# Group norm of the second block in two parts, six banks for centred sums, and a table load ahead of the last copy

**Profiler page.** One profiled execution on the slowest core, in us unless ns is written; L12 is line 12 of the kernel. 1 busy time (PEld: TensorE's weight loads), 2 busy tenths in 40 slices (PEclk: granted clock), 3 DMA queues, 4 the chain that ended last, 5 costly groups with the idle time before them and its releaser, 6 DMA issues.

```text
span 378.0 us, 15737 instructions
## 1 busy us (share of the span) xinstructions
PE 326.2 (86%) x6968; PEld 209.4 (55%) x6968; DVE 268.6 (71%) x451; ACT 225.4 (60%) x429; POOL 139.9 (37%) x117
## 2 busy tenths in 40 slices
PE   4957989989999999999999999998743999539984
PEld 3822447666676776777676677665411444215553
DVE  1863368877888887888887898875386799957232
ACT  1342377766676775777766767844241987854263
POOL 2004446546546545546456466434084000000000
PEclk9986799999999999999999999999885999958999
DMA  8400000000000000000000000000000000000113
GB/s 229 162 1 2 2 2 4 3 5 3 4 4 3 6 3 3 3 5 4 3 4 5 3 3 6 3 3 3 3 0 0 0 1 0 0 2 0 55 55 113
DMA packets 9106, 6.78 MB, mean 18 GB/s; under 512 B 464, under 2 KB 8784, under 8 KB 9040
## 3 DMA queue, kind: packets, MB, share of 16 engines
q1 hardware_dynamic: 8768, 5.65, 4.9%
q10 hardware_dynamic: 272, 0.13, 0.1%
HBM read 3.68 MB, written 2.10 MB: 15 GB/s over the span
## 4 chain that ended last, share of the span: by engine, by line
PE 73%; DVE 16%; ACT 4%; issue 4%; DMA 1%; POOL 0%; SPq 0%; DVEq 0%; ACTq 0%
PE st_both L722 16%; DVE rden L553 8%; PE num_den L801 6%; PE num_den L812 6%; PE bank L822 5%; PE bank L832 5%; PE st_both L735 4%; PE bank L893 4%; PE num_den L893 4%; PE bank L787 3%; PE st_both L885 3%; PE bank L780 3%; PE s_both L674 3%; PE s_both L885 3%; DVE arena L602 2%
## 5 line engine op out<-in xcount | busy, mean ns | idle before, releaser
L293 POOL TENSOR_TENSOR arena<-kT,mat 128x512 bf16<-128x512 f32 x64 | 65.3, 1041 | 114.0 <-ACT kT L362 114.0
L343 ACT ACTIVATE arena<-st_both 128x1024 f32<-128x1024 f32 x64 | 65.6, 1024 | 66.7 <-PE st_both L735 66.3
L546 DVE TENSOR_REDUCE neg_max<-s_both 128x16 bf16<-128x1024 f32 x64 | 78.4, 1224 | 31.4 <-PE s_both L706 30.7
L722 PE MATMUL st_both<-arena,kT 32*64 32x256 f32 x1024 | 73.7, 399 | 3.6 <-ACT arena L343 3.2
L553 DVE RECIPROCAL rden<-num_den 128x128 f32<-128x128 f32 x64 | 60.8, 953 | 21.4 <-PE num_den L812 20.1
L297 POOL TENSOR_TENSOR arena<-qT,mat 128x1024 f32<-128x1024 f32 x32 | 60.7, 1895 | 0.0
L801 PE MATMUL num_den<-arena 128*32 128x64 f32 x2048 | 41.9, 221 | 3.9 <-issue 1.8
L722 PEld LDWEIGHTS st_both<-arena,kT 32*64 32x64 f32 x1024 | 33.3, 134 | 14.9 <-ACT arena L343 4.4
L812 PE MATMUL num_den<-arena,mat 128*32 128x128 f32 x1024 | 41.0, 277 | 0.1
L801 PEld LDWEIGHTS num_den<-arena 128*32 128x32 f32 x2048 | 34.5, 110 | 8.3 <-DVE rden L553 5.9
L706 PE MATMUL s_both<-arena 32*64 32x256 bf16 x512 | 31.3, 281 | 1.6 <-DVE neg_max L546 0.9
(11 more groups left out here) (113 smaller groups left out, 513.2 us busy)
## 6 DMA issues: line engine op xcount, KB each, us to landing
gate<-x SPq DMA_DIRECT2D x8, 256.0 KB, 4.8
out<-o_sb SPq DMA_DIRECT2D x7, 256.0 KB, 2.3
mat<-mats SPq DMA_DIRECT2D x1, 739.0 KB, 6.1
th_raw<-bmats SPq DMA_DIRECT2D x1, 672.0 KB, 6.6
mat<-mats SPq DMA_DIRECT2D x1, 128.0 KB, 2.2
out<-o_sb SPq DMA_DIRECT2D x1, 128.0 KB, 1.9
out<-o_sb ACTq DMA_DIRECT2D x1, 128.0 KB, 2.3
vec<-vecs SPq DMA_DIRECT2D x1, 5.0 KB, 5.6
```

The source lines that it names most:

```text
L293: nc.gpsimd.tensor_tensor(kbd_v[l][:, :, half], by_head(kT[l])[:, :, half], head_only[:, :, half], ALU.mult).then_inc(k_bd[l], 1)
L343: act.activation(P_row[:, v], st_both[:], ACT.Exp).then_inc(exp_done[l], 1)
L546: nc.vector.tensor_reduce(neg_max[:, :, v * 2 * QH:(v + 1) * 2 * QH], s_both[:].rearrange("p s (c k) -> p s c k", k=WTOK), AX.X, ALU.max, ...
L722: mm(st_win[rows_of[i // 2], i % 2, par], kT[l][quad[i], at_w], qbd_v[l][quad[i], :, at_w], start=par == 0, stop=False)
```

**Starting point.**

| what | value |
|---|---|
| time, median of 3 runs | 377.71 us (376.78 to 378.06) |
| the profiled execution's own time | 380.42 us |
| its span | 378.0 us |
| PE busy | 326.2 us (86%) |
| DVE busy | 268.6 us (71%) |
| ACT busy | 225.4 us (60%) |
| POOL busy | 139.9 us (37%) |
| mean granted TensorE clock | 0.946 |

**Reference program.**

```python
def reference(x, ...):
    def _L0_conv_ref(x, w_qkv, b_qkv, w_o, b_o):      # windowed attention, then shifted windows
        m = x.shape[0]
        y = _mhsa(_window_partition(x), w_qkv, b_qkv, w_o, b_o, None)
        y = _window_reverse(y)
        ys = jnp.roll(y, shift=(-SH, -SW), axis=(1, 2))
        ...
        ys = _mhsa(_window_partition(ys), w_qkv, b_qkv, w_o, b_o, mask)
        ys = _window_reverse(ys)
        return jnp.roll(ys, shift=(SH, SW), axis=(1, 2))

    def _L1_conv_ref(x, Wi, bi, Wl, bl, Wg, bg, Wo, bo, gamma, beta, lower_bound):
        ...
        inp = jax.nn.silu(x @ Wi + bi)
        gate = jax.nn.silu(x @ Wg + bg)
        lam = lb + (1.0 - lb) * jax.nn.sigmoid(x @ Wl + bl)
        inp = (1.0 - lam) * inp
        hiddens = _bidir(inp, lam, 0) + _bidir(inp, lam, 1)   # linear scans, both ways, along two axes
        mu = jnp.mean(hiddens, axis=-1, keepdims=True)
        var = jnp.mean(jnp.square(hiddens - mu), axis=-1, keepdims=True)
        feat = (hiddens - mu) * jax.lax.rsqrt(var + 1e-05) * gamma + beta
        return feat * gate @ Wo + bo

    def _gn(v, G=32, eps=1e-05):
        B_, H_, W_, C_ = v.shape
        g = v.reshape(B_, H_, W_, G, C_ // G)
        m = jnp.mean(g, axis=(1, 2, 4), keepdims=True)
        s = jnp.var(g, axis=(1, 2, 4), keepdims=True)
        return ((g - m) / jnp.sqrt(s + eps)).reshape(v.shape)
    ...
    x = x + _L0_conv_ref(_gn(x), ...)
    x = x + _L1_conv_ref(_gn(x), ..., 0)
    return x
```

**Change tried.** The bias of the attention output is added to the residual x2 once, early on ACT, instead of being folded into statistics and shift. The second group norm is made in two calls: for 30 images in the slot of the last unit, and for the last two images behind it. The xn2 images are spread over DVE (7 and the last 2), POOL (9) and ACT (14). The memory of xn2 moves to the front of the arena. The residual by columns is copied by ACT between the gates. Centred sums get eight places in six banks, and the variance and the projection one bank each where each had two. On ACT, the table load and the first square stand ahead of the last copy of scan inputs, and on DVE the first normalization stands between the two halves of the last scans. Lines that only declare names and semaphores are left out of the diff.

```diff
@@ -106,6 +105,8 @@
         ARENA = SLOTS * SCANS + 2 * IMAGES * HALF_TOK
+        FIRST = slice(0, PAIRS - 1)
+        LAST = slice(PAIRS - 1, PAIRS)
         arena = sb("arena", [128, ARENA])
@@ -121,9 +122,10 @@
         at[0] = 0
+        xn2 = part(IMAGES * HALF_TOK)
         fwd_r, bwd_r = ([part(IMAGES * LEN_R) for _ in range(SLOTS)] for _ in range(2))
         fwd_b, bwd_b = ([part(SIDE * LEN_B) for _ in range(SLOTS)] for _ in range(2))
-        xn2, x2_cols = part(IMAGES * HALF_TOK), part(IMAGES * HALF_TOK)
+        x2_cols = part(IMAGES * HALF_TOK)
@@ -151,8 +153,8 @@
         q_ps, k_ps = bank[4][:, 0:TOK], bank[5][:, TOK:2 * TOK]
-        gate_ps, hc_ps = [b[:] for b in bank[0:4]], [b[:] for b in bank[4:8]]
-        var_ps, out_ps = gate_ps[0:2], gate_ps[2:4]
+        gate_ps, hc_ps = [b[:] for b in bank[0:4]], [bank[i][:] for i in (4, 5, 6, 7, 0, 1, 4, 5)]
+        out_ps, var_ps = gate_ps[2], gate_ps[3]
         y_ps, v_ps = bank[5][:, 0:TOK], bank[4][:, TOK:2 * TOK]
@@ -230,6 +233,10 @@
+        early = [n + g * PAIRS for n in range(PAIRS - 1) for g in range(2)]
+        xn2_dve_images, xn2_pool_images, xn2_act_images = early[0:7], early[7:16], early[16:]
+        of_pairs = lambda t, ns: t.rearrange("p (g n) -> p g n", g=2)[:, :, ns]
+
         def all_slots(slot):
@@ -299,11 +306,11 @@
-            pool.wait_ge(y_out[2], PAIRS * 4)
-            pool.wait_ge(prep_act, 5)
-            for k in range(COLS):
-                nc.gpsimd.tensor_scalar(x2_cols[:, k * CTOK:(k + 1) * CTOK].rearrange("p (b r) -> p b r", b=IMAGES),
-                                        x2_by_col[:, :, k], res_bias[:], None, ALU.add).then_inc(x2_cols_done, 1)
+            pool.wait_ge(prep, 14)
+            for b in xn2_pool_images:
+                cs = slice(b * HALF_TOK, (b + 1) * HALF_TOK)
+                nc.gpsimd.tensor_scalar(xn2[:, cs], x2[:, cs], rstd2[:, b:b + 1], shift2[:, b:b + 1],
+                                        ALU.mult, ALU.add).then_inc(xn2_pool, 1)
@@ -325,16 +332,16 @@
             act.activation(bo_full[:], bank[4][:, 0:1], ACT.Identity, bias=V["bo"]).then_inc(prep_act, 1)
-            act.wait_ge(prep_act, 4)
-            act.activation(res_bias[:], bo_full[:], ACT.Identity, bias=V["bout"]).then_inc(prep_act, 1)
-
-            act.wait_ge(prep, 7)
-            def reciprocal_std(rstd_n, n, calls):
-
-                act.activation(tmp[:, 1, 0:n], tmp[:, 2, 0:n], ACT.Ln, bias=gn_eps[:]).then_inc(std_done, 1)
+            act.wait_ge(prep, 6)
+            def reciprocal_std(log, var, rstd_n, calls):
+
+                act.activation(log, var, ACT.Ln, bias=gn_eps[:]).then_inc(std_done, 1)
                 act.wait_ge(std_done, 2 * calls + 1)
-                act.activation(rstd_n[:], tmp[:, 1, 0:n], ACT.Exp, scale=-0.5).then_inc(std_done, 1)
-            reciprocal_std(rstd1, PAIRS, 0)
+                act.activation(rstd_n, log, ACT.Exp, scale=-0.5).then_inc(std_done, 1)
+            reciprocal_std(tmp[:, 1, 0:PAIRS], tmp[:, 2, 0:PAIRS], rstd1[:], 0)
+
+            def reciprocal_std2(ns, calls):
+                reciprocal_std(of_pairs(tmp[:, 1, :], ns), of_pairs(tmp[:, 2, :], ns), of_pairs(rstd2[:], ns), calls)
@@ -378,10 +385,16 @@
                     exp(*c, 0)
+                if c == (2, PAIRS - 1):
+                    act.wait_ge(prep, 13)
+                    reciprocal_std2(FIRST, 1)
                 if live(*d) and d[0] == 1:
...
                     values(*b)
+                if b == (1, 0):
+                    act.wait_ge(stat_done, PAIRS // 2)
+                    act.activation(x2[:], x2[:], ACT.Identity, bias=bo_full[:]).then_inc(biased, 1)
                 if live(*c):
@@ -389,15 +402,14 @@
-            act.wait_ge(prep, 18)
-            reciprocal_std(rstd2, IMAGES, 1)
-            act.preload_act_table_set("silu_and_others")
-            act.wait_ge(prep, 21)
-            for g in range(IMAGES // 4):
-                b = 4 * g + 3
+            act.wait_ge(prep, 14)
+            for b in xn2_act_images:
                 cs = slice(b * HALF_TOK, (b + 1) * HALF_TOK)
...
                                scale=rstd2[:, b:b + 1]).then_inc(xn2_act, 1)
+            act.wait_ge(prep, 20)
+            reciprocal_std2(LAST, 2)
+            act.preload_act_table_set("silu_and_others")
@@ -420,30 +432,35 @@
+            def residual_by_col(k):
+                act.activation(by_image(x2_cols[:, k * CTOK:(k + 1) * CTOK]), x2_by_col[:, :, k], ACT.Identity,
+                               bias=V["bout"]).then_inc(x2_cols_done, 1)
+
             def inputs_by_row(k):
...
             act.wait_ge(zeroed, 2)
-            for k in range(COLS + 1):
-                if k < COLS:
-                    gates_in(k)
-                if k == 0:
-                    inputs_by_row(0)
-                elif k >= 2:
-                    inputs_by_row(k - 1)
+            gates_in(0)
+            inputs_by_row(0)
+            gates_in(1)
+            act.wait_ge(y_out[2], PAIRS * 4)
+            for k in range(2, COLS):
+                gates_in(k)
+                inputs_by_row(k - 1)
+                residual_by_col(k - 2)
             act.preload_act_table_set("natural_log_exp_and_others")
...
                 wait(act, var_done, k - 1)
-                act.activation(square[k % 2], hc_ps[k % 4], ACT.Square).then_inc(sq_done, 1)
+                act.activation(square[k % 2], hc_ps[k], ACT.Square).then_inc(sq_done, 1)
...
                 wait(act, normed_done, k - 1)
-                act.activation(rstd[k % 2], var_ps[k % 2], ACT.Ln, bias=ln_eps[:]).then_inc(ln_done, 1)
+                act.activation(rstd[k % 2], var_ps, ACT.Ln, bias=ln_eps[:]).then_inc(ln_done, 1)
@@ -452,11 +469,16 @@
                 wait(act, stored[k % 2], DMA_INC * (k // 2))
-                act.activation(o_sb[k % 2][:], out_ps[k % 2], ACT.Copy).then_inc(o_done, 1)
-            for t in range(COLS + 3):
+                act.activation(o_sb[k % 2][:], out_ps, ACT.Copy).then_inc(o_done, 1)
+            squares(0)
+            inputs_by_row(COLS - 1)
+            squares(1)
+            for k in range(COLS - 2, COLS):
+                residual_by_col(k)
+            for t in range(1, COLS + 3):
                 if 1 <= t <= COLS:
                     logarithms(t - 1)
-                if t < COLS:
+                if 2 <= t < COLS:
                     squares(t)
@@ -492,31 +514,50 @@
-            def group_sums():
-
-                m0, m1 = stats[:, :, 1], stats[:, :, 4]
-                nc.vector.tensor_tensor(sums[:, 0, :], m0, m1, ALU.add)
-                nc.vector.tensor_tensor(tmp[:, 0, :], m0, m0, ALU.mult)
-                nc.vector.tensor_tensor(tmp[:, 1, :], m1, m1, ALU.mult)
-                link(nc.vector.tensor_tensor(tmp[:, 2, :], stats[:, :, 2], stats[:, :, 5], ALU.add))
-                link(nc.vector.tensor_tensor(tmp[:, 3, :], tmp[:, 0, :], tmp[:, 1, :], ALU.add))
-                link(nc.vector.scalar_tensor_tensor(sums[:, 1, :], tmp[:, 2, :], 1.0 / 64, tmp[:, 3, :],
+            def group_sums(ns):
+
+                m0, m1, s0, s1 = (of_pairs(stats[:, :, i], ns) for i in (1, 4, 2, 5))
+                t = [of_pairs(tmp[:, i, :], ns) for i in range(4)]
+                nc.vector.tensor_tensor(of_pairs(sums[:, 0, :], ns), m0, m1, ALU.add)
+                nc.vector.tensor_tensor(t[0], m0, m0, ALU.mult)
+                nc.vector.tensor_tensor(t[1], m1, m1, ALU.mult)
+                link(nc.vector.tensor_tensor(t[2], s0, s1, ALU.add))
+                link(nc.vector.tensor_tensor(t[3], t[0], t[1], ALU.add))
+                link(nc.vector.scalar_tensor_tensor(of_pairs(sums[:, 1, :], ns), t[2], 1.0 / 64, t[3],
                                                     ALU.mult, ALU.add))
-            def group_scales(ps, n, rstd_n, shift_n, std_count):
-
-                link(nc.vector.tensor_copy(tmp[:, 0, 0:n], ps[:, 0:n]))
-                link(nc.vector.tensor_copy(tmp[:, 3, 0:n], ps[:, n:2 * n]))
-                link(nc.vector.tensor_tensor(tmp[:, 1, 0:n], tmp[:, 0, 0:n], tmp[:, 0, 0:n], ALU.mult))
-                link(nc.vector.tensor_tensor(tmp[:, 2, 0:n], tmp[:, 3, 0:n], tmp[:, 1, 0:n], ALU.subtract))
-                link(nc.vector.tensor_scalar(tmp[:, 3, 0:n], tmp[:, 0, 0:n], -1.0, None, ALU.mult))
+            def group_variance(mean, mean_sq, neg_mean, temp, var):
+                link(nc.vector.tensor_scalar(neg_mean, mean, -1.0, None, ALU.mult))
+                link(nc.vector.tensor_tensor(temp, mean, neg_mean, ALU.mult))
+                link(nc.vector.tensor_tensor(var, mean_sq, temp, ALU.add))
+
+            def group_shift(neg_mean, rstd_n, shift_n, std_count):
                 dve.wait_ge(std_done, 2 * std_count)
-                link(nc.vector.tensor_tensor(shift_n[:], tmp[:, 3, 0:n], rstd_n[:], ALU.mult))
-
-            group_sums()
+                link(nc.vector.tensor_tensor(shift_n, neg_mean, rstd_n, ALU.mult))
+
+            def second_norm(ps, ns, calls):
+
+                n = ns.stop - ns.start
```

(128 more changed lines are left out.)

**Estimate beforehand.** A serial chain ahead of the gates is waited on first; TensorE bounds the scans. 377.7 - 9.0 + 0.7 - 7.0 - 3.0 + 1.5 = 360.9 us; with a possible 1 us from the clock, 360.0, range 356.0 to 366.0.

**After the run.** Faster: a run takes 4.4% less time than it did.

The changed kernel takes 360.03 us (median of 4, 358.53 to 361.25) against 377.6 us before (376.78 to 378.06). The ratio is 0.9563, with a 95% interval of 0.9513 to 0.9612, so the kernel is 17.6 us faster. The profiled execution took 358.53 us, its span is 355.7 us and its mean granted clock 0.966. It is the fastest of the four, and the three others have spans of 356.9, 359.1 and 358.9 us.

What follows compares the result with a forecast made beforehand.

Steps and rivals of the forecast that it cites:

- GpSimd, which was feared as a way to a slower kernel: GpSimd's nine images and ScalarE's copies delay gates and scans 2 us a column, single banks serialize the tail: 387 us; slower: 0.02.
- The gates' start: Between attention and gates: with two of 32 images left there, the gates start near 280.3 us instead of 289.3, 9.0 less.
- the chain from the last statistics to the last shift: Ahead of the last images: 5.3 us before, estimated 4.1 without two bias additions, two copies and the closing shift correction.
- The last unit was to slip by 0.7 us: In attention's last unit: early norm work goes largely into VectorE's idle 5.33 us; 0.7 us allowed for what slips in.
- The large bias addition: On ScalarE, early in the kernel: it should fall into an idle stretch; no cost was given.
- The residual copies on ScalarE: In the scans, bound by TensorE: eight copies of some 0.65 us each roughly fill ScalarE's slack, counted as nothing.
- Moving two centred sums into TensorE's idle stretch: From 326.5 to 335.5 us: two more banks let two sums of 3.6 us each leave the tail, 7.0 us less.
- VectorE's shorter wait for the first normalization: At the last scans: the 4.68 us wait shrinks as scans go on and the table comes sooner; about 3.0 us gained.
- The single banks and the lower clock: In the tail: single variance and output banks lengthen rounds, first products may run at the lower clock; 1.5 us lost.
- nothing was to change behind the last variance: From the last variance (368.94 us) to the end: unchanged at 9.1 us.
- The clock at the gates: At the gates' start: a higher TensorE clock would return another 1 us.

**Why the prediction was right, and which of its steps were not.**

**The time.** The forecast was 360.0 us with a range of 356 to 366, and the kernel took 360.03, against 377.6 before. The agreement to the tenth is partly luck, as single terms were off by up to 2.4 us, in both directions.

**The main cause.** Two idle stretches of a chain of stages were filled, and both gains are shown. First, from the last statistics of attention to the first gate product it took 13.82 us before and takes 3.73 now. Second, from the end of the seventh column's scans to the end of the kernel it took 43.33 and takes 34.57. With the tail as before, the kernel took 369.67 us; with the new tail and the old norm it took 365.73; so neither part makes the gain by itself. Of the 8.8 us of the second stretch, the two moved centred sums are worth 7.6 and the new places of the table load, first square and first normalization 1.3, each read from a kernel with that part alone put back; the residual copies on ScalarE cost 1.8. The remaining 1.6 or so belong to the new order of variances, projections and banks, which no run isolated. Nor did GpSimd, which was feared as a way to a slower kernel, hold up the gates: its nine images took 4.04 us and were done at 271.15, ahead of the last statistics.

**The gates' start was forecast 9.0 us earlier; the stretch became 10.1 shorter.** The mechanism was right and the chain from the last statistics to the last shift mis-sized. It was put at 4.1 us and took 2.98. In the kernel before, three of its small operations on VectorE took 0.42 to 0.59 us and the others 0.19 to 0.28; after the change, on two images, all take 0.16 or 0.17. When the 30 early images were held back until the last shift, the stretch was 9.59 us and the kernel took 364.79. So writing them during the last unit is worth 5.9 of the 10.1 us.

**The last unit was to slip by 0.7 us; at the full clock it did not.** From the start of its last maximum to its last statistics the last unit of attention took 10.57 us with the early norm inside, and 10.56 in the kernel with the old norm and the new tail; in both its second score product took 1.09 us. Where that product took 1.98 us, at half the clock, the unit took 11.77 us in the kernel before, and 11.77, 12.71, 12.89 and 12.91 in four kernels with the early norm, so that a cost at the lower clock is not excluded. The large bias addition did fall into idle time: it took 3.71 us on ScalarE, which then still waited 0.41 us for the first scores.

**The residual copies on ScalarE were counted as free; this step failed.** It was argued that they roughly fill its slack in the scans. They do not make the scans end later, as TensorE stays the limit: in 17.5 us of them ScalarE's busy time rose from 15.87 to 17.26 us. But ScalarE came out of the scans some 1.2 us later, as its table load began 2.34 us ahead of the end of the seventh column's scans, and 3.56 ahead of it with the copies put back on GpSimd. Two of the eight copies stand behind the scans, 1.34 us ahead of the first logarithm, and this was not looked at. With the copies on GpSimd the last output copy came 2.4 us sooner behind that event, and the stretch to the end was 1.84 us shorter (32.73 against 34.57).

**Moving two centred sums into TensorE's idle stretch was forecast at 7.0 us; this step held.** With the two put back into the tail and all else kept, the stretch from the seventh column's scans to the end was 42.19 us, 7.6 longer, and the kernel took 366.25. Of the 7.6, 7.06 are there when the third variance begins, and they are the products' own time. The other 0.55 come at the very end, where the last output copy waited for a store. The clock has little part in it: behind the longer idle stretch TensorE lost 0.94 and 0.29 us on two variances and 1.0 on the 16 products, but the next centred sum took 3.60 us, not 4.68, and part of the slow variances fell into time that was idle in the changed kernel.

**3.0 us were to come from VectorE's shorter wait for the first normalization; this step failed.** The wait did shrink, from 4.68 to 1.15 us, and the last scans ended 3.5 us sooner. But when the table load, the first square and the first normalization were put back to their old places, the last scans ended 3.2 us later and the stretch to the end grew by 1.3 only. That kernel took 359.3 us, so by the times it is not shown that the new places gain anything. After the centred sums have moved, TensorE's order decides: the last sum stands behind the third variance and the first projection, and began at 332.77 us in that kernel although its inputs were there from 331.06 on. The wait held up no centred sum in the kernel before either. There the last scans ended at 345.57 us and the last sum began at 358.33, and the fifth sum, whose bank that normalization frees, followed the second variance at 340.72 without idle time.

**The single banks and the lower clock were to cost 1.5 us, and nothing was to change behind the last variance.** The last four rounds (variance, projection) take 2.28 to 2.41 us each, against 2.29 and 3.55 for the last two before, so the single banks cost 0.1 us a round or so; as the order of the projections changed too, this was not tested by itself. But from the last variance product to the end it takes 10.45 us now and 9.06 before, since three projections stand behind it in TensorE's order and not two. The lower clock came, but it was there before as well. After waits for the delayed logarithm TensorE ran at a granted clock of 0.59 from 324.7 to 328.5 us, and the centred sum there took 4.68 us, not 3.60. That is a part of what the copies cost, as without them it took 3.70. The two variances ahead of it took 1.10 and 1.75 us. In the kernel before, the first two took 2.05 and 2.08 and the sum behind them 4.34, so the change lost nothing to the clock there.

**The clock at the gates was hoped to return 1 us; it did not at their start.** The first four products of the gates took 3.75 us before and after, and VectorE's first scan input came 4.51 us behind the first gate in both. The shorter wait ahead of them did not help. In the kernel before, TensorE had idled 7.95 us; in the changed kernel it idled 0.37 us, but its granted clock was 0.59 between the last statistics and the gates, while it was busy for 2.50 of 3.73 us. From the first gate to the end of the seventh column's scans 0.5 us was gained (45.36 to 44.85), which is less than the 0.9 us by which this stretch differs between kernels with the same code in it. The Trainium skill says, on its page "TensorE: Matmul & The Clock Gate", in the section on the HAM clock gate, that the engine starts at the lower of two levels after idling. The trace of the kernel before agrees: behind the 7.95 us of idle time four products took 3.75 us, where four of them take 1.88 at the full clock.

**Fitting the sum to the measured time.** The three stretches behind attention give 10.1, 0.5 and 8.8 us, together 19.4, and 0.75 us more come from the start of the kernel up to the first unit: 0.2 from the first norm's shorter chain, and the rest not from the change, as 0.5 were there in the kernel with the old norm too. The medians differ by 17.6 only, 1.8 less than the three stretches; the two profiled executions differ by 22.3, since the one before was 2.8 us above its median and the one after 1.5 below. What does not fit lies in the attention part, which ended between 271.03 and 275.53 us in eight profiles of kernels whose attention is nearly the same. One source of this is seen: from the start of the last maximum to the last statistics the last unit took 10.6 us in the three profiles where its second score product took 1.09 us, and 11.8 to 12.9 in the five where it took 1.98, at half the clock. Whether the early norm makes the lower clock there more frequent stays open: three of six kernels with the early norm had 12.7 or more, while the one with the old norm and the new tail had 10.56 and the kernel before 11.77. One profile each does not settle it.

**The table load.** Before and after the change it takes 1.28 us, and the square begins 0.01 or 0.02 us behind it. The Trainium skill, on its page "ScalarE: Activation LUTs", in the section "What ACT_TABLE_LOAD costs", gives about 1283 ns for the load, which this trace matches, and another 1380 ns of drain for every switch, which it does not show: the load started 0.02 us or less behind the end of the operation ahead of it. The measurement decides, and the load has 1.28 us here.

**What to carry to other kernels.**

Look for stretches in which the bounding engine has no work, and ask which later work has its inputs ready by then and lacks only a place to be written: here two more banks let 7 us of products move into such a stretch, and the rounds that had to share single banks for it took some 0.1 us more. Work that depends on nearly all of the data can be split so that only the last piece stays behind the last producer. When one thing is shortened, do not add up all the waits that shrink: after the sums had moved, new places that let the last scans end 3.2 us sooner were worth 1.3 us at the end. And work moved onto an engine with slack on average cost 1.8 us in the tail, since the engine came late to the one place where it had no slack, and two pieces of the work stood there.

**What the runs showed of the hardware that was not expected.**

Nearly the same attention code ended up to 4.5 us apart in different kernels' profiles. In the last unit this goes with the granted clock: the second score product took 1.98 us in the kernel before and 1.09 in the kernel with the old norm and the new tail, whose attention code is the same. The Trainium skill says, on its page "TensorE: Matmul & The Clock Gate", in the section "What's actually happening", that the number of slow products at a kernel's start differs from run to run of the same kernel. These two profiles show such a difference in the middle of the work.

While GpSimd copied the residual, three of VectorE's operations of 128x32 took 0.42 to 0.59 us and the others 0.19 to 0.28. One and the same line took 0.59 us there and 0.19 in the first norm, where GpSimd did no more than clear small tiles. That GpSimd's copies are the cause was not tested.
